# Attention stage of a graph network: scores, radial weights and half sums take other places in the order

### What is the reference?

```python
msg_s = (s_n @ Ws_src)[src] + (s_n @ Ws_dst)[dst]
msg_v = ...                                   # the same for the vectors
w1 = rbf @ W_rbf                              # "radial weights", one row of 384 for each edge
m1_s, m1_v = _cg_tp(msg_s, msg_v, y0, y1, w1[:, :CS], ...)
a = (m1_s @ W_alpha).reshape(e, H, AS_)
a = jnp.where(a > 0, a, 0.2 * a)              # "leaky"
a = jnp.sum(a * alpha_dot, axis=-1, keepdims=True)   # scores, 4 heads
amax = jax.ops.segment_max(a, dst, num_segments=n)
ex = jnp.exp(a - amax[dst])
...
val_v = val_v * jax.nn.sigmoid(val_s @ Wg)[..., None]   # "gated vectors"
val_s = jax.nn.sigmoid(val_s)
m2_s, m2_v = _cg_tp(val_s, val_v, y0, y1, w2_ss, ...)
hs = (m2_s @ Ws_vlin).reshape(e, H, AS_)
...
agg = jax.ops.segment_sum(alpha * h, dst, num_segments=n)
```

### What was edited?

`scores` is split into four steps, one for each tile of 128 edges, and `values` into its three products; TensorE's list alternates them. `radial` is split by bank, each with the wait that frees its own bank, in the order 0, 2, 3, 1, with the last tile of the scores behind bank 0. On VectorE `activated` is split into `leaky` and `gated`, and `halves` runs between them. The semaphores `w1_done` and `dd_done` now count four for each block.

```diff
-                after(sp, w1_done, m - 1)
+                after(sp, w1_done, G * (m - 1))
...
-                dve.wait_ge(w1_done, m + 1)
+                dve.wait_ge(w1_done, G * m + G)
...
-            def activated(b, i):
+            def leaky(b, i):
...
+            def gated(b, i):
...
                 dve.wait_ge(vv_done, m + 1)
                 dve.wait_ge(tg_done, m + 1)
...
-                     (0, maxima), (0, scale), (1, activated), (0, halves), (0, combine), depth=U)
+                     (0, maxima), (0, scale), (1, leaky), (0, halves), (1, gated), (0, combine), depth=U)
...
-                act.wait_ge(dd_done, m + 1)
+                act.wait_ge(dd_done, G * m + G)
...
-            def radial(b, i):
-                m, c, q = U * i + b, b % 2, (U // 2) * i + b // 2
-                pe.wait_ge(rbf_loaded[c], 16 * (q + 1))
-                after(pe, vvt_done, m)
-                after(pe, tv_done, m)
-                after(pe, evac, 4 * m)
-                for g in range(G):
-                    last = nc.tensor.matmul(bank(g)[:, 0:E1], rbf[:, c, g * P:(g + 1) * P], e.wrbf[:, :],
-                                            start=True, stop=True)
-                last.then_inc(w1_done, 1)
+            def radial(g):
+                def f(b, i):
+                    m, c, q = U * i + b, b % 2, (U // 2) * i + b // 2
+                    if g == 0:
+                        pe.wait_ge(rbf_loaded[c], 16 * (q + 1))
+                        after(pe, tv_done, m)
+                    if g == 2:
+                        after(pe, tg_done, m)
+                    if g == 1:
+                        after(pe, vvt_done, m)
+                    nc.tensor.matmul(bank(g)[:, 0:E1], rbf[:, c, g * P:(g + 1) * P], e.wrbf[:, :],
+                                     start=True, stop=True).then_inc(w1_done, 1)
+                return f
...
-            def scores(b, i):
...
-                for g in range(G):
-                    o, tile = B[2][:, H * g:H * g + H], slice(g * P, (g + 1) * P)
-                    nc.tensor.matmul(o, lk[:, c, tile], e.ad4[:, :], start=True, stop=False)
-                    last = nc.tensor.matmul(o, eq_t[:, c, tile], minus[:, c, :], start=False, stop=True)
-                last.then_inc(dd_done, 1)
+            def scores(tiles):
+                def f(b, i):
...
+                    for g in tiles:
...
+                    last.then_inc(dd_done, 1)
+                return f
...
-                     (1, turn((0, 1))), (1, turn((2, 3))), (1, values), (0, scores), (2, radial), (0, sums),
+                     (1, turn((0, 1))), (1, turn((2, 3))), (1, alpha_value), (0, scores((0,))),
+                     (1, gate), (0, scores((1,))), (1, value_v), (0, scores((2,))), (2, radial(0)), (0, scores((3,))),
+                     (2, radial(2)), (2, radial(3)), (2, radial(1)), (0, sums),
                      depth=U)
```

More of the change, by code:

```diff
@@ L1812, in combine @@
                 last.then_inc(pp_done, 1)
-            def activated(b, i):
+            def leaky(b, i):
                 m, c, q = U * i + b, b % 2, (U // 2) * i + b // 2
                 dve.wait_ge(raw_done, m + 1)
-                after(dve, dd_done, m - 1)
+                after(dve, dd_done, G * (m - 1))
                 nc.vector.scalar_tensor_tensor(out=lk[:, c, :], in0=raw[:, :], scalar=0.2, in1=raw[:, :],
                                                op0=ALU.mult, op1=ALU.max).then_inc(lk_done, 1)
+            def gated(b, i):
+                m, c, q = U * i + b, b % 2, (U // 2) * i + b // 2
                 dve.wait_ge(vv_done, m + 1)
@@ L1843, in same_t @@
                 act.wait_ge(other_done, m + 1)
-                after(act, dd_done, m - 1)
+                after(act, dd_done, G * (m - 1))
                 nc.scalar.activation(eq_t[:, c, :], other[:, c, :], ACT.Relu, bias=1.0, scale=-1.0).then_inc(eqT_done, 1)
@@ L1940, in products @@
                 return f
-            def scores(b, i):
-                m, c, q = U * i + b, b % 2, (U // 2) * i + b // 2
-                pe.wait_ge(diff_done, m + 1)
-                pe.wait_ge(eqT_done, m + 1)
-                for g in range(G):
-                    o, tile = B[2][:, H * g:H * g + H], slice(g * P, (g + 1) * P)
-                    nc.tensor.matmul(o, lk[:, c, tile], e.ad4[:, :], start=True, stop=False)
-                    last = nc.tensor.matmul(o, eq_t[:, c, tile], minus[:, c, :], start=False, stop=True)
-                last.then_inc(dd_done, 1)
+            def scores(tiles):
+                def f(b, i):
+                    m, c, q = U * i + b, b % 2, (U // 2) * i + b // 2
+                    if tiles[0] == 0:
+                        pe.wait_ge(diff_done, m + 1)
+                        pe.wait_ge(eqT_done, m + 1)
+                    for g in tiles:
+                        o, tile = B[2][:, H * g:H * g + H], slice(g * P, (g + 1) * P)
+                        nc.tensor.matmul(o, lk[:, c, tile], e.ad4[:, :], start=True, stop=False)
+                        last = nc.tensor.matmul(o, eq_t[:, c, tile], minus[:, c, :], start=False, stop=True)
+                    last.then_inc(dd_done, 1)
+                return f
             def turn(ks):
@@ L1965, in turn, with alpha_value @@
                 return f
-            def values(b, i):
+            def alpha_value(b, i):
                 m, c, q = U * i + b, b % 2, (U // 2) * i + b // 2
@@ L1972, in values, with gate @@
                     .then_inc(al_done, 1)
+            def gate(b, i):
+                m, c, q = U * i + b, b % 2, (U // 2) * i + b // 2
                 pe.wait_ge(evac, 4 * m + 3)
@@ L1975, in values, with value_v @@
                     .then_inc(gate_done, 1)
+            def value_v(b, i):
+                m, c, q = U * i + b, b % 2, (U // 2) * i + b // 2
                 pe.wait_ge(evac, 4 * m + 4)
```

### What did one profiled run look like?

One profiled execution on the slowest core, in us unless ns is written; L12 is line 12 of the kernel. 1 busy time (PEld: TensorE's weight loads), 2 busy tenths in 40 slices (PEclk: granted clock), 3 DMA queues, 4 the chain that ended last, 5 costly groups with the idle time before them and its releaser, 6 DMA issues. The chain is left out here.

```text
span 23667.3 us, 289165 instructions
## 1 busy us (share of the span) xinstructions
PE 17660.5 (75%) x71478; PEld 11576.9 (49%) x71478; DVE 16016.9 (68%) x29314; ACT 7149.3 (30%) x22162; POOL 14778.2 (62%) x12485
## 2 busy tenths in 40 slices
PE   3000067777777999999999999997888867777766
PEld 1000044444444555555555555554555555555555
DVE  4400666666655888888888888886555555654777
ACT  0000011111112444444444444443444422222111
POOL 0777545555543777777777777775777757775000
PEclk9999998888876888888888888887999989998666
DMA  4111033333332333333333333333555544444000
GB/s 154 43 51 51 24 91 98 98 98 98 98 85 67 84 82 81 82 81 82 81 82 81 82 81 82 82 82 83 145 144 144 138 118 114 115 114 101 8 8 9
DMA packets 1677627, 2038.34 MB, mean 86 GB/s; under 512 B 738646, under 2 KB 1178186, under 8 KB 1666966
## 3 DMA queue, kind: packets, MB, share of 16 engines
q0 software_dynamic: 550672, 962.87, 17.3%
q1 hardware_dynamic: 1106630, 999.26, 13.5%
q10 hardware_dynamic: 20160, 74.11, 0.8%
HBM read 1376.36 MB, written 658.69 MB: 86 GB/s over the span
## 5 line engine op out<-in xcount | busy, mean ns | idle before, releaser
L1677 POOL DMA_INDIRECT att_from_src<-table_src,att_records x1808 | 2519.4, 1393 | 1265.5 <-DMA att_records<-records 742.8
L1677 POOL DMA_INDIRECT att_from_dst<-table_dst,att_records x1808 | 2834.6, 1568 | 551.0 <-issue 551.0
L1449 POOL DMA_INDIRECT rad_gathered<-table,rad_records x1808 | 1789.9, 990 | 1669.8 <-DMA rad_records<-records 1135.5
L662 PE MATMUL lin_total<-lin_terms,lin_same_node 128*128 128x320 f32 x7232 | 2097.4, 447 | 420.7 <-issue 279.2
L778 PE MATMUL mes_total<-mes_terms,mes_same_node 128*128 128x272 f32 x7232 | 1869.2, 416 | 647.8 <-DVE mes_terms L742 646.0
L715 POOL DMA_INDIRECT mes_terms<-h,mes_records x1808 | 1915.4, 1059 | 609.4 <-issue 521.7
L605 POOL DMA_INDIRECT lin_gathered<-table,lin_records x1808 | 1910.9, 1057 | 607.5 <-issue 508.9
L375 POOL DMA_INDIRECT records<-bucket_records,bucket_place_i x1616 | 1717.9, 1063 | 685.8 <-issue 492.3
L778 PEld LDWEIGHTS mes_total<-mes_terms,mes_same_node 128*128 128x128 f32 x7232 | 1411.3, 200 | 1105.5 <-DVE mes_terms L742 662.1
L662 PEld LDWEIGHTS lin_total<-lin_terms,lin_same_node 128*128 128x128 f32 x7232 | 1381.3, 195 | 1136.7 <-issue 527.6
L1921 PE MATMUL att_front<-w_rbf,att_rbf 80*128 80x384 f32 x3616 | 1906.3, 691 | 18.8 <-DMA att_rbf<-features_ordered 16.8
(11 more groups left out here) (318 smaller groups left out, 40998.7 us busy)
## 6 DMA issues: line engine op xcount, KB each, us to landing
sums<-lin_sums SPq DMA_DIRECT2D x452, 320.0 KB
sums<-mes_sums SPq DMA_DIRECT2D x452, 272.0 KB
att_row<-features_ordered SPq DMA_DIRECT2D x452, 256.0 KB
sums<-rad_sums SPq DMA_DIRECT2D x452, 192.0 KB
features_ordered<-rad_turned SPq DMA_DIRECT2D x452, 166.0 KB
att_rbf<-features_ordered SPq DMA_DIRECT2D x452, 160.0 KB
rad_records<-records SPq DMA_DIRECT2D x452, 128.0 KB
att_records<-records SPq DMA_DIRECT2D x452, 128.0 KB
```

Source lines behind the costliest of these rows:

```text
L662: last = nc.tensor.matmul(total[b % 2][:, k, 0:HALF], eq[:, b % 2, g, :], terms[:, b % 2, g, 2 * k:2 * k + 2, :].rearrange("p k w -> p (k ...
L1449: pool.indirect_dma_start(out=rows_g[:, b, g, :], out_offset=None, in_=e.tab0[:, :], in_offset=bass.IndirectOffsetOnAxis(ap=rec[:, b, g, S ...
L1677: pool.indirect_dma_start(out=to[:, c, g, :], out_offset=None, in_=table[:, :], in_offset=bass.IndirectOffsetOnAxis(ap=rec[:, b, g, col:co ...
```

### What were the times without the change?

| quantity | value |
|---|---|
| time, median of 3 | 23703.78 us (23681.05 to 23711.75) |
| profiled execution: time / span | 23669.03 us / 23667.3 us |
| busy: TensorE, VectorE | 17660.5 us (75%), 16016.9 us (68%) |
| busy: ScalarE, GpSimd | 7149.3 us (30%), 14778.2 us (62%) |
| granted TensorE clock, mean of the span | 0.873 |

### What was expected?

The prediction took TensorE to bound the stage, with VectorE capping the gain at 2.4 us a block. It took 1.3 us over 452 blocks, 590 us, off 23704 us, giving about 23110 us, range 22780 to 23640 us.

### What happened to the run time?

Faster: a run takes 4.2% less time than it did.

The changed kernel takes 22698.67 us (median of 4 runs, 22688.88 to 22714.62) against 23694.6 us for the kernel before in the same session: a ratio of 0.958, 95% interval 0.9563 to 0.9597, or 996 us less. The work is the same; both kernels execute 71,478 matrix multiplications and 29,314 VectorE instructions. The range of the prediction, 22780 to 23640 us, was missed on the fast side.

The account below looks back on a forecast made before the run.

Parts of the forecast that it names:

- TensorE bounds the stage: Between 9000 and 13000 us, where the change acts, TensorE sets the pace: busy 3951.60 of 4000 us, VectorE 3508.07.
- The narrow run lowers the clock: Sixteen 4-column multiplications in one run precede a half-clock stretch, 5.8 us of each block; dealing them out removes most of it.
- its price of up to 2.9 us a block: In TensorE's block, up to half of the 5.8 us slow stretch, 2.9 us, would come off if it went altogether.
- VectorE caps the gain at 2.4 us: In each block of the stage, VectorE's 16.9 us of work out of 19.3 us limits the gain to 2.4 us.
- A little over half the cap, 1.3 us a block: Expected gain in each block of the stage: 1.3 us of the 2.4 us cap, 590 us over 452 blocks.
- the loop through the radial weights: Chain of radial weights, messages, turned messages and radial weights again, expected to end near 17 us in a block.
- The discount for chains of equal length: TensorE, VectorE and the radial-weight loop, all near 17 us, wait for each other, so 1.3 of 2.4 us is gained.
- Half sums ahead of the gated vectors cost VectorE nothing: On VectorE, the earlier half sums cost nothing and delay only bank 1, now written last; no gain was assigned.
- the jam that was forecast: In each block, three chains ending close together near 17 us would wait for each other.
- The rival, that TensorE's load as a whole lowers the clock: The clock falls despite dealing; later exponentials and gated vectors add 90 us, ending at 23795 us; chance of slower 0.09.

### Why the prediction missed: the mechanism held, the size did not

**Main cause of the outcome.** The kernel became 996 us faster because TensorE's granted clock in the attention stage rose from 0.85 to 1.00. What had lowered it was the run of sixteen 4-column multiplications. With those dealt out between wide products and nothing else changed, the kernel took 22823.3 us, 878 us less, at clock 1.00. With all other parts of the change in and the narrow products in one run, it took 23689.5 us, a ratio of 0.9994 to the kernel before, at clock 0.85. With the old order kept and wide products that nobody reads put into the narrow run, it took 23217.61 us: 1.7 us more work a block, and still 1.1 us less time. Once the clock is up, the half sums ahead of the gated vectors add their part: with only these put back behind, the changed kernel took 22939.59 us, 267 us more.

**TensorE bounds the stage: right.** It was busy 3951.60 of 4000 us in the kernel before, and the parts of the change that only helped the other engines changed nothing as long as the narrow run kept it the bound.

**The narrow run lowers the clock: right, and its price of up to 2.9 us a block was nearly right.** The prediction put 5.8 us of each block at 1.2 GHz and took half of that as TensorE's loss. The kernel with the added products, at full clock and with TensorE still the bound, puts it at 2.8 us. "TensorE: Matmul & The Clock Gate" of the Trainium skill says in Part 1, under "What's actually happening", that the throttled state is the default and that activity releases it. The traces agree on the two levels, 0.50 and 1.00. The same section's table names the lower state idle. In the kernel before, the profile counts TensorE busy 1.00 in every slice from the narrow run at 10006 us to the fall at 10008 us, where the clock shows 0.90 and then 0.50, so here the clock fell on an engine that the profile does not call idle:

```profile
10006.00:10007.00 1.00, 1.00 (x11) 1.00 (x11) 1.00 (x2) 0.09 (x1) 0.69 (x2) 1.00 0.22 49
...
10008.00:10009.00 1.00, 1.00 (x5) 0.58 (x4) 1.00 (x4) 0.97 (x2) 0.70 (x1) 0.90 0.00 0
```

**VectorE caps the gain at 2.4 us: right.** The prediction took VectorE's busy time as the shortest a block can get. Its work in a block was 17.0 us before (3508.07 us over 206.3 blocks; 16.9 in the prediction, which counted 207) and is 16.8 us after (3922.82 us over 233.5 blocks), and it is now busy 98% of the time. The waits that the prediction named, 1.8 us a block for the radial products and 0.2 for the sums, leave out 0.3 for the spread scores, which brings them to 2.4 in all (492 us over 206.3 blocks).

**"A little over half the cap, 1.3 us a block": wrong, and this step made the miss.** The prediction held that TensorE, VectorE and the loop through the radial weights, all near 17 us, would wait for each other and lose 1.1 us of the 2.4. Measured was a gain of 2.3 us, with a block of 17.1 us, 0.3 us above VectorE's own work. In the changed kernel VectorE waits 0.5 us in all for the radial products and 1.0 us for the sums, over 233 blocks, and 0.3 us a block for gathered rows; nothing else of size. The discount for chains of equal length was taken with no row behind it, and so was the length of the loop. VectorE meets each radial product already finished, and of TensorE's own idle time, 149.6 us or 0.6 us a block, 94.0 us lie in one place, ahead of the sums, where VectorE hardly waits for the result (1.0 us in all).

**"Half sums ahead of the gated vectors cost VectorE nothing": right, and too little.** The prediction gave this part no worth. Once the clock is up, the score pieces ahead of the vector-value product make VectorE wait 0.54 us a block for it; the half sums, 1.5 us of VectorE's work, fill that hole. Putting them back behind cost 267 us on the same chip. Part of the jam that was forecast was real, 0.5 us a block, and the change had brought its own remedy. Of the 411 us between the forecast and the result, 267 are this term, put at nothing, and the rest, some 144 us, is the discount.

**Banks released one by one: not shown to matter.** With the clock low the whole set of other parts gave nothing. The kernel with the dealing alone and the changed kernel with the half sums put back behind differ in the release and in the place of the last score piece, and the one with the finer release was slower, 22939.59 against 22823.3 us. Its clock fell in about every fifth block, and the waits of VectorE that go with these falls, 57.4 us over 225.8 blocks, are 115 us over 452 blocks, as much as the two are apart. Why the clock falls there and never in the other between 9000 and 13000 us, though TensorE waits about as long ahead of the sums (160.4 us over 225 blocks against 142.5 over 230), stays open. The dealing and the earlier half sums with the old release were not run together, so what the release is worth beside them is open too.

**The rival, that TensorE's load as a whole lowers the clock: fell.** The kernel with the added wide products has more TensorE work in a block, and its clock is 1.00.

### What carries over to other kernels?

Read the granted clock beside the busy share, stage by stage: where TensorE is the bound, is busy all the time and the clock is below 1, look in the slices ahead of the fall for a run of products with few columns, and try dealing it out between wide ones; two pieces of eight took the same time as four of four here. Test such a suspicion with a wide product that nobody reads: if the clock rises and the kernel gets faster with more work, the clock was the cost. When the bound moves to another engine, its busy time is a good first guess of the new length (16.8 us against 17.1 measured here) unless a row shows a wait that will stay. Look for the wait that the new order makes: independent work of that engine, put just ahead of it, filled the hole here.

### What did the runs show of the hardware that was not expected?

- The clock fell with no idle slice before it: in the changed kernel with its narrow products in one run again, TensorE is counted busy 1.00 in the slices from 10010 to 10014 us, and the clock goes from 1.00 through 0.96 to 0.50 there.
- The fall comes late, on other work. The wide radial products paid for the narrow ones (696 ns each before, 507 after), and so did the sums behind them (468 and 316 ns).
- The clock can fall in one block and not in the next of the same kernel. With the half sums behind, TensorE waits ahead of the sums in all 225 blocks between 9000 and 13000 us, 0.7 us each on average, and the clock falls 41 times. In the changed kernel it waits 94.0 us in all there, in about half of the blocks, and the clock falls once. What picks the block stays open.
